# Softplus by one ScalarE function, a match-replace gate and a new first pair in a fused scan and expert kernel

## What was changed

Softplus becomes one ScalarE activation from PSUM into `dt_u`, in a table of its own, so a chunk loads four tables where it loaded two; the steps `log1p_exp`, `correction` and `softplus_sum` are gone. `times_dt` and `set_far` go from VectorE to GpSimd for all chunks but the first. The gate finds the two largest exponentials, replaces them by 0 in a copy (`match_replace`) and takes the difference. All experts are weighed by ScalarE and added by GpSimd. The first unit's u goes by TensorE into PSUM, is multiplied by B from there, and is scanned in two halves; the first eight units come in another order. The last scan writes PSUM. The slots of all jobs are set anew, the ring of decays has 4 places, and decays are issued 3 units ahead.

```diff
-DEC_RING, HS_RING, HC_RING, YSC_RING = 3, 3, 4, 2
+DEC_RING, HS_RING, HC_RING, YSC_RING = 4, 3, 4, 2
-PRE_JOBS = ["tr", "xc0", "xc1", "dt", "x0", "v0", "B", "x1", "v1", "d0", "d1", "tn", "u0", "u1", "e0", "e1", "m0a"]
+PRE_JOBS = ["tr", "xc0", "xc1", "dt", "tn", "v0", "v1", "B0", "e0", "B1", "e1"]
+FIRST = [(0, 0), (1, 0), (0, 1), (1, 1), (2, 0), (2, 1), (3, 0), (3, 1)]
...
-LEAD = 2
+LEAD = 3
-DVE_EXPERTS = [20, 30, 31]
+DVE_EXPERTS = []
...
@@ gpsimd
+        def times_dt(eng, k, b):
+            wait_emptied(eng, f"v{b}", k)
+            wait_silu(eng, "xc", k, b)
+            eng.tensor_tensor(dt_u[:, b, 1, :], dt_u[:, b, 0, :], xc[:, k % 2, b], ALU.mult).then_inc(u_done, 1)
...
+            def gate_scores(k):
+                pool.tensor_tensor(gw[:, :, :], gex[:, :, 0:EXPERTS], grest[:, :, 0:EXPERTS], ALU.subtract)\
+                    .then_inc(gate_pool, 1)
...
+                pool.tensor_tensor(score[:, k % 2], gw[:, :, :], grs[:, :, None].to_broadcast([P, TPC, EXPERTS]), ALU.mult)\
...
@@ scalar
+                if job == ("v0" if k > 0 else "dt"):
+                    act.preload_act_table_set("softplus")
...
                 elif job in ("v0", "v1"):
-                    act.activation(ev[:, b, :], src[:, :], ACT.Abs, bias=cols[:, V_BDT + b:V_BDT + b + 1])\
-                        .then_inc(abs_done, 1)
-                    ins = act.activation(rl[:, b, :], src[:, :], ACT.Relu, bias=cols[:, V_BDT + b:V_BDT + b + 1])
+                    for pair in range(b * HALF_PAIRS, (b + 1) * HALF_PAIRS) if k > 0 else ():
+                        wait_replicas(act, k - 1, pair)
+                    ins = act.activation(dt_u[:, b, 0, :], src[:, :], ACT.Softplus, bias=cols[:, V_BDT + b:V_BDT + b + 1])
...
+                if job == "v1":
+                    act.preload_act_table_set("exp_and_others")
...
@@ vector
+                for i in range(TPC):
+                    ins = dve.match_replace(grest[:, i, :], gtop[:, i, :], gex[:, i, :], 0.0)
...
+            def first_unit(i):
+                dve.wait_ge(u_spread, i + 1)
+                wait_emptied(dve, "B", 0)
+                dve.tensor_tensor(pdbu[:, i, :], pdbu[:, 2 + i, :], B_first[:, 0, :], ALU.mult).then_inc(first_done if i == 0 else dbu_done, 1)
+                dve.wait_ge(*((first_done if i == 0 else dbu_done), 1))
+                dve.wait_ge(decay_done, 2 * i + 1)
+                ins = dve.tensor_tensor_scan(hs[:, 0, i, :], dec[:, 0, i, :], pdbu[:, i, :], 0.0, ALU.mult, ALU.add)
...
+                states = pdbu[:, 0:2] if n == UNITS - 1 else hs[:, n % HS_RING]
...
-                    dve.tensor_tensor(hc[:, n % HC_RING, :, t], hs[:, n % HS_RING, :, t],
+                    dve.tensor_tensor(hc[:, n % HC_RING, :, t], pdbu[:, 0:2, t],
...
@@ tensor
+            def spread_u(i):
+                pe.wait_ge(u_done, 1)
+                pe.matmul(pdbu[:, 2 + i, :], copies(i), dt_u[:, 0, 1, :], start=True, stop=True).then_inc(u_spread, 1)
```

More of the change, by code:

```diff
@@ L16 @@
 EXPERTS, HID = 8, 256
+TOP = 2
+PADS = EXPERTS - TOP
 EPS = 1e-5
@@ L81 @@
 }, {
-    "gate_y": [23, 37], "last_table": [35],
+    "gate_y": [22, 34], "last_table": [45],
 }]
 START = {
-    "second": [1], "gate": [1, 2, 3, 4, 5, 5, 5, 5, 6, 7, 8, 8, 9, 9, 10], "gate_e": [0], "gate_p": [2, 7, 8],
-    "third": [12],
-}
-AHEAD = [2, 3, 1, 2, 2, 2, 2, 2, 1, 2, 1, 2, 3, 4, 2, 3, 3, 2, 3, 1, 4, 3, 2, 2, 2, 2, 3, 1, 2, 2, 2, 0]
-LEAD = 2
+    "second": [1], "gate": [1, 1, 2, 2, 3, 3, 4, 5, 6, 6, 7, 7, 10], "gate_e": [0], "gate_p": [7], "third": [7],
+}
+AHEAD = [2, 9, 5, 2, 3, 2, 2, 3, 2, 2, 4, 3, 3, 4, 3, 4, 1, 2, 2, 3, 3, 6, 2, 4, 3, 3, 2, 1, 2, 3, 2, 2]
@@ L90 @@
+LEAD = 3
 LAG = 7
-DVE_EXPERTS = [20, 30, 31]
+DVE_EXPERTS = []
 AUX = 3
+FIRST_B = 2
 BUSY = {"row": 3, "tr": 2, "xc1": 2}
 THIRDS, PIECE = 3, CH * STATES // P
-OWN = {"o"} | {f"{a}{i}" for a in "xdue" for i in range(2)} | {f"y{e}" for e in range(EXPERTS)} | {f"m{e}{b}" for e in range(EXPERTS) for b in "ab"}
+OWN = {"o"} | {f"{a}{i}" for a in "e" for i in range(2)} | {f"y{e}" for e in range(EXPERTS)} | {f"m{e}{b}" for e in range(EXPERTS) for b in "ab"}
 SLOTS = {n: [(j, 0) for j in EARLY[n]] for n in EARLY}
@@ L99 @@
     for n, jobs in TABLE[c].items():
-        SLOTS.setdefault(HALF * c + n, []).extend((j, c if j in OWN else c + 1) for j in jobs)
-for m in range(1, UNITS // HALF_PAIRS):
+        SLOTS.setdefault(HALF * c + n, []).extend((j, c if j in OWN else c + 1) for job in jobs
+                                                  for j in (("v0", "v1") if job == "v" else (job,)))
+for m in range(FIRST_B, UNITS // HALF_PAIRS):
     SLOTS.setdefault(4 * m - AHEAD[m], []).insert(0, ("B", m))
 SLOTS = {n: SLOTS[n] for n in sorted(SLOTS)}
-JOBS = [(j, 0) for j in PRE_JOBS] + [(j, k) for n in SLOTS for j, k in SLOTS[n] if j[-1] != "<"]
+PRE = [("B", int(j[1])) if j[0] == "B" else (j, 0) for j in PRE_JOBS]
+JOBS = PRE + [(j, k) for n in SLOTS for j, k in SLOTS[n] if j[-1] != "<"]
 STARTED = {(j[:-1], k) for n in SLOTS for j, k in SLOTS[n] if j[-1] == "<"}
@@ L110, in place @@
     k, b = n // PER_CHUNK, n // PER_HALF % DB
+    if n < PER_HALF:
+        return k, *FIRST[n]
     return k, n // HALF_PAIRS % QUADS, HALF_PAIRS * b + n % HALF_PAIRS
 def by_dve(job, k):
-    return job in ("gl", "o") or (job, k) in (("xc0", 0), ("v0", 0)) or job[0] == "y" and EXPERTS * k + int(job[1]) in DVE_EXPERTS
+    return job in ("gl", "o") or (job, k) in (("xc0", 0), ("B", 0)) or job[0] == "y" and EXPERTS * k + int(job[1]) in DVE_EXPERTS
 def at_slot(n):
@@ L126 @@
 END_SLOT = max(max(SLOTS), CHUNKS * HALF + LAG)
-GATE_STEPS = 8
-GATE_POOL = 5
+GATE_STEPS = 6
+GATE_POOL = 2
 def steps_at(n, name):
@@ L200, in mamba_moe @@
         off_r = sb("off_r", [P, TILES])
-        one = sb("one", [P, 1])
         gmx = sb("gmx", [P, TPC])
         glc = sb("glc", [P, TPC, EXPERTS])
[L204 to L210, removed]
+        gex = sb("gex", [P, TPC, EXPERTS + PADS])
+        gtop = sb("gtop", [P, TPC, EXPERTS])
+        gvs = sb("gvs", [P, TPC, EXPERTS])
+        grest = sb("grest", [P, TPC, EXPERTS + PADS])
         gs2 = sb("gs2", [P, TPC])
-        gvn = sb("gvn", [P, TPC, 2])
-        goh = sb("goh", [P, 2, TPC, EXPERTS])
         grs = sb("grs", [P, TPC])
-        gw = sb("gw", [P, 2, TPC, EXPERTS])
+        gw = sb("gw", [P, TPC, EXPERTS])
         score = sb("score", [P, 2, TPC, EXPERTS])
@@ L278, in mamba_moe @@
         ov_dram = out.rearrange("b (h p) d -> p (b h) d", p=P)
-        order_a = [job for job in JOBS if not by_dve(*job) and (job[0] != "B" or job[1] == 0)]
+        order_a = [job for job in JOBS if not by_dve(*job) and (job[0] != "B" or job[1] < FIRST_B)]
         order_v = [job for job in JOBS if by_dve(*job)]
@@ L291, in wait_emptied @@
         def wait_emptied(eng, job, k):
-            if job == "B" and k > 0:
+            if job == "B" and k >= FIRST_B:
                 eng.wait_ge(dbu_done, HALF_PAIRS * (k + 1))
@@ L408, in _ @@
             for k in range(CHUNKS):
+                if k == 0:
+                    fetch_rows(0)
+                    repeat_dt_u(0, 1)
                 repeat_C(k)
@@ L438, in times_C, with set_far @@
                               ALU.mult).then_inc(hc_last if n == UNITS - 1 else hc_done, 1)
[L440 to L448, removed]
-            wait_emptied(eng, f"v{b}", k)
-            eng.tensor_tensor(dt_u[:, b, 0, :], lg1p[:, b, :], rl[:, b, :], ALU.add).then_inc(dt_done, 1)
+        def times_dt(eng, k, b):
+            wait_emptied(eng, f"v{b}", k)
+            wait_silu(eng, "xc", k, b)
+            eng.tensor_tensor(dt_u[:, b, 1, :], dt_u[:, b, 0, :], xc[:, k % 2, b], ALU.mult).then_inc(u_done, 1)
+        def set_far(eng, k, b):
+            eng.wait_ge(u_done, DB * k + b + 1)
+            eng.memset(dt_u[:, b, 0, 0:CH:SEQ], FAR).then_inc(far_done, 1)
         @block.gpsimd
@@ L460, in _ @@
                                base=0, pattern=[[-1, P]], channel_multiplier=1).then_inc(consts, 1)
-            for e in range(EXPERTS):
-                pool.memset(iota8[:, :, e:e + 1], float(e)).then_inc(consts, 1)
-            pool.memset(one[:, :], 1.0).then_inc(ones, 1)
+            pool.memset(gex[:, :, EXPERTS:], -1.0).then_inc(padded, 1)
+            pool.memset(gtop[:, :, TOP:], -1.0).then_inc(padded, 1)
             pool.memset(ones_sq[:, :], 1.0).then_inc(row_set, 1)
-            pool.memset(dec[:, 0, :, 0:CH:SEQ], 0.0).then_inc(zeroed, 1)
             def first_roots():
@@ L580, in _ @@
             selectors()
-            wait_emptied(pool, "B", 0)
-            for i in range(2):
-                wait_emptied(pool, f"x{i}", 0)
-                pool.tensor_tensor(xB[:, i], xB[:, i], B_first, ALU.mult).then_inc(xB_done, 1)
             pool.wait_ge(far_done, 1)
@@ L594, in _ @@
                     times_C(pool, n // 2)
-                for k, b in steps_at(n, "sum_dt"):
-                    softplus_sum(pool, k, b)
-                for k, i in steps_at(n, "gate_p"):
```

(170 more changed lines are left out.)

136 lines of the change are left out of this document (45 added, 91 removed), and 30 rows, old and new, of the table TABLE.

## The program it belongs to

```python
xn = layernorm(x)
# branch 1: selective scan over 256 channels x 16 states
xc = silu(conv(rmsnorm(xn) @ W_in)); z = ...
dt, Bm, Cm = split(xc @ W_x)
dt = softplus(dt @ W_dt + b_dt)
h[t] = exp(dt * A) * h[t-1] + (dt * xc) * Bm      # A = -exp(A_log)
y = sum_s(h * Cm) + D_skip * xc
s = xn + (y * silu(z)) @ W_out
# branch 2: experts
p = softmax(xn @ Wg); v, i = top_k(p, 2); score = onehot(i) * v / sum(v)
g = silu(sum_e(score[e] * (relu(xn @ W1[e] + b1[e]) @ W2[e] + b2[e])))
out = x + s * g
```

## The kernel as it stood

| what | before |
|---|---|
| time, median of 3 runs (lowest to highest) | 289.54 us (288.85 to 291.62) |
| span of the profiled execution | 288.3 us |
| VectorE (DVE) busy | 264.4 us, 92% |
| TensorE (PE) busy | 262.9 us, 91% |
| GpSimd (POOL) busy | 241.5 us, 84% |
| ScalarE (ACT) busy | 227.4 us, 79% |
| products with C on GpSimd, 63 | 148.6 us, 2372 ns each |
| decays on ScalarE, 126 | 86.8 us, 724 ns each |
| ScalarE table loads, 9 | 1283 ns each |
| softplus sums on GpSimd, 12 | 15.2 us, 1270 ns each |
| experts weighed by VectorE, 3 (12 operations) | 3.4 us |
| of these behind the last scan (8 operations, from 279.35 us on) | 2.33 us |
| gate on VectorE: sum, reciprocal, comparison | 0.7, 0.7, 1.2 us |
| gate on VectorE: index search, 16 times | 3.5 us with its loads |

### Its profile

How to read it: one execution, slowest core, us unless ns; L and a number is a source line. 1 busy time by engine, 2 the same in 40 slices (tenths; PEclk the granted TensorE clock), 3 DMA queues, 4 the chain that set the end, 5 groups by cost and what they waited for, 6 DMA issues and landing times. The chain is left out here.

```text
span 288.3 us, 4291 instructions
## 1 busy us (share of the span) xinstructions
PE 262.9 (91%) x1239; PEld 134.3 (47%) x1239; DVE 264.4 (92%) x322; ACT 227.4 (79%) x444; POOL 241.5 (84%) x204
## 2 busy tenths in 40 slices
PE   6999989789999999789999999579999999997991
PEld 3533434344646453127564634126456555553461
DVE  5699999829999999998999996999999999999994
ACT  1487895999978877998998966999986875895830
POOL 5408996758999996768999999899999997999784
PEclk9999999999999999979999999999999999999997
DMA  6939761033048005725084007551067940000002
GB/s 175 287 109 200 156 160 43 7 103 58 7 93 189 14 0 127 164 58 103 7 182 114 0 2 163 129 138 24 7 147 184 208 119 2 0 0 2 2 1 73
DMA packets 18631, 25.65 MB, mean 89 GB/s; under 512 B 6456, under 2 KB 11951, under 8 KB 18608
## 3 DMA queue, kind: packets, MB, share of 16 engines
q1 hardware_dynamic: 17986, 24.71, 36.6%
q0 software_dynamic: 192, 0.52, 0.8%
q10 hardware_dynamic: 430, 0.14, 0.2%
HBM read 8.13 MB, written 1.31 MB: 33 GB/s over the span
## 5 line engine op out<-in xcount | busy, mean ns | idle before, releaser
L437 POOL TENSOR_TENSOR hc<-hs,Ct 128x1024 f32<-128x1024 f32 x63 | 148.6, 2372 | 10.9 <-DVE hs L990 10.8
L990 DVE TENSOR_TENSOR_SCAN hs<-dec,pdbu 128x1024 f32<-128x1024 f32 x64 | 144.1, 2274 | 0.9 <-ACT dec L636 0.4
L636 ACT ACTIVATE dec<-rep,negA 128x512 f32<-128x512 f32 x126 | 86.8, 724 | 4.1 <-DVE hs L990 2.4
L976 DVE TENSOR_TENSOR pdbu<-rep,px 128x1024 f32<-128x1024 f32 x62 | 73.5, 1217 | 7.6 <-PE px L1228 5.7
L1271 PEld LDWEIGHTS px<-w,hT 128*128 128x128 f32 x512 | 59.8, 192 | 14.7 <-ACT hT L770 6.1
L1265 PE MATMUL px<-xnT,w 128*128 128x512 f32 x128 | 64.3, 617 | 2.2 <-ACT ysc L759 1.1
L1271 PE MATMUL px<-w,hT 128*128 128x128 f32 x512 | 63.3, 278 | 1.5 <-ACT hT L770 1.1
L770 ACT ACTIVATE hT<-px,cols 128x512 f32<-128x512 f32 x64 | 43.7, 694 | 6.1 <-PE px L1265 6.0
L576 POOL TENSOR_TENSOR acc<-acc,ysc 128x512 f32<-128x512 f32 x29 | 38.6, 1332 | 6.1 <-ACT ysc L759 5.9
L759 ACT ACTIVATE ysc<-px,score 128x128 f32<-128x128 f32 x116 | 32.9, 368 | 13.3 <-PE px L1271 13.1
L1143 PE MATMUL py<-hc,rsel 128*32 128x512 f32 x252 | 36.7, 619 | 0.0
(11 more groups left out here) (184 smaller groups left out, 290.9 us busy)
## 6 DMA issues: line engine op xcount, KB each, us to landing
rep<-dt_u SPq DMA_DIRECT2D x116, 128.0 KB, 2.4
Ct<-bc_rows SPq DMA_DIRECT2D x16, 256.0 KB, 4.9
w<-in_L_ffn_W SPq DMA_DIRECT2D x1, 1024.0 KB
x_sb<-in_L_attn_x SPq DMA_DIRECT2D x1, 768.0 KB, 5.5
out<-xn SPq DMA_DIRECT2D x3, 256.0 KB, 2.7
rep<-dt_u POOLq DMA_DIRECT2D x4, 128.0 KB, 3.7
win<-in_L_attn_W_in SPq DMA_DIRECT2D x1, 256.0 KB, 2.9
bc_rows<-dtp SPq DMA_DIRECT2D x4, 64.0 KB, 1.9
```

What stands on the lines that cost most here:

```text
L437: eng.tensor_tensor(hc[:, n % HC_RING], hs[:, n % HS_RING], Ct[:, k % 2, j:j + 1, :].to_broadcast([P, 2, CH]), ALU.mult).then_inc(hc_last ...
L636: act.activation(dec[:, n % DEC_RING, i, :], rep[:, q, 0, :], ACT.Exp, scale=negA[:, q, j:j + 1])\
L976: dve.tensor_tensor(pdbu[:, at:at + 2, :], rep[:, 2 * pair:2 * pair + 2, 1, :], B[:, None, :].to_broadcast([P, 2, CH]), ALU.mult).then_inc ...
L990: dve.tensor_tensor_scan(hs[:, n % HS_RING].rearrange("p b t -> p (b t)"), dec[:, n % DEC_RING].rearrange("p b t -> p (b t)"), pdbu[:, at: ...
```

## A guess before measuring

VectorE was taken to bound the kernel, busy 264.4 of 288.3 us. Savings of 12.8 us steady, 4 and 2.1 at the start and 1 at the end made 20 us; 60%, 12 us, gave 277.5 us, range 272 to 283.5.

## Timing with the edit

Faster: a run takes 3.9% less time than it did.

The changed kernel takes 278.37 us (median of 4, 277.72 to 280.8) against 289.91 us before (median of 4, 288.85 to 291.62). The ratio is 0.9613, 95% interval 0.9556 to 0.967, so 11.5 us or 3.9% faster. The profiled span went from 288.3 to 275.9 us.

What follows compares the result with a forecast made beforehand.

Steps and rivals of the forecast that it cites:

- VectorE bounds the kernel, so work taken from it is gained: Stretch of scans: VectorE, busy 264.4 of 288.3 us, sets the time; work taken from it gains 12.8 us.
- GpSimd trades two sums for one product: Softplus and dt work: GpSimd gives up two softplus sums a block and takes one product; no separate gain stated.
- The start, forecast as 4 us up to the first scan and 2.1 for the second block's softplus: Start: first half scan near 22.3 instead of 26.29, 4 us; second block's correction and sums go, 2.1 us.
- The end, forecast as 1 us: End: the product with C, two halves of 1262 ns, falls by about 1 us when it reads PSUM.
- the weighed experts hidden: Last chunk: 2.3 of the experts' 3.4 us lie behind the last scan while TensorE works; only 1.1 counts.
- The rival of late decays behind six more table loads: ScalarE's six more table loads make decays late, costing scans 15.4 us: 293 us; 0.04 for slower by over 1%.
- The discount to 60% of 20 us: Whole sum: TensorE and GpSimd were busier than VectorE from 140 to 180 us, so 12 of 20 us counted.

## Afterwards

### Why the prediction came out where it did

The forecast was 277.5 us with a range of 272 to 283.5; 278.37 was measured. The size was met, but the step that carried it failed, so that the number came so near is in part luck.

**Failed: VectorE bounds the kernel, so work taken from it is gained.** The bookkeeping was right: between first and last scan VectorE's busy time fell by 12.1 us (237.4 to 225.4). But in the old order such work is worth next to nothing. In the kernel before, cutting VectorE's corrections and dt products to 8 of 512 columns took 4.2 us off VectorE and gave a ratio of 0.9976 (0.9941 to 1.0011). All the new work put in the old slots, decays two ahead, took 290.81 us, ratio 1.0008 (0.9979 to 1.0037): the same work as in the changed kernel, and VectorE idle for 27.3 us of the stretch instead of 15.3, with 12.4 us of waits for TensorE's spread of B where the changed kernel has 6.6. The prediction read a 92% busy share as a bound. Nor does waiting least make one: before, VectorE idled 13.2 us between first and last scan and TensorE 16.3.

**The main cause of the gain is the removed work together with the slots set anew for it and the decays issued three units ahead.** With the new work in place only that corner is fast: old slots and two ahead 290.8 us, old slots and three ahead 290.6, new slots and two ahead 291.9, new slots and three ahead 278.4. The traces show what each does. Before its products with B VectorE waited 16.9 and 17.6 us with the old slots (two and three ahead), 8.8 and 9.3 with the new ones; for decays its scans waited 4.2 and 0.0 us with the old slots, 15.0 and 0.0 with the new ones. So the new slots shorten the wait for B, and the third decay ahead removes the wait for decays. The prediction left slots and depth out of its sum. Nor does the order do it with VectorE loaded more than before: with 17.8 us of operations that nothing waits for put on VectorE in the new order (241.1 us busy between first and last scan, 237.4 before) the kernel took 291.9 us. In that order VectorE's time does count: these pads made the scans' stretch 14.7 us longer, and dt products put back on VectorE, 7.9 us more work, 7.7 us longer. So VectorE comes near a bound only where the other engines' queues are laid so that its inputs are there. Whether TensorE holds the pace beside it is not shown: it was busy for 230.0 us of the changed kernel's 240.7, and no run changed its work alone. Which of the new slots matter was not taken apart. Among those moved are TensorE's spreads of B, from the third on 2.8 slots ahead of their use on the mean instead of 2.1 (`AHEAD`); that this is what shortened the wait for B was not tried.

**GpSimd trades two sums for one product.** As said (15.2 us of sums became 7.6 us of products), but no gain of its own: moving those products to VectorE took them off GpSimd and the kernel became 6.6 us slower. GpSimd isn't free either: nine operations that nothing waits for, 9.4 us together, put on GpSimd in the changed kernel cost 5.2 us.

**The start, forecast as 4 us up to the first scan and 2.1 for the second block's softplus.** The first half scan was put at 22.3 us and came at 23.27, since VectorE waited 1.28 us for TensorE's spread of u. The start gave 3.0 us; what the second block saved lies in the stretch of scans.

**The end, forecast as 1 us.** The last product with C fell from 2 x 1262 to 2 x 686 ns, as said. Still the tail became 0.6 us longer. The chain of ScalarE and GpSimd in the changed kernel's tail, read from its timeline:

```profile
264.32 1.15 ACT L723 ACTIVATE ysc<-px,score 128x128 f32<-128x128 f32 x4 [2.21 <-PE px L1176]
265.48 1.28 ACT L779 ACT_TABLE_LOAD   x1
265.61 1.28 POOL L560 TENSOR_TENSOR acc<-acc,ysc 128x512 f32<-128x512 f32 x1 [1.14 <-ACT ysc L723]
266.78 1.15 ACT L623 ACTIVATE acc<-acc 128x512 f32<-128x512 f32 x2
267.49 1.27 POOL L542 TENSOR_TENSOR xn<-xn,acc 128x512 f32<-128x512 f32 x1 [0.60 <-ACT acc L623]
...
271.68 0.86 DVE L976 TENSOR_TENSOR xn<-xn,acc 128x256 f32<-128x256 f32 x1 [2.41 <-POOL xn L592]
```

The last expert now goes through ScalarE and GpSimd, the table load comes behind it, and GpSimd finishes the chunk before only then, so VectorE waits 2.41 us at the end. The prediction called the weighed experts hidden and did not ask who does them afterwards. This is read from the trace, not tried.

**The rival of late decays behind six more table loads.** Its mechanism is real: with the changed kernel's slots and decays issued two units ahead instead of three VectorE waited 15.0 us for them in seven waits, up to 4.1 us behind a table load, two softplus passes and a load, and the kernel took 291.9 us (the rival said 293). The loads were eight more, not six (17 against 9), since the start took two as well. The change keeps it off with its third decay ahead.

**The discount to 60% of 20 us.** It gave 12 us, near the 11.5 measured, by luck: it was meant for limits on TensorE and GpSimd, and it stood on a sum whose terms, in the old order, are worth next to nothing.

### What to carry to other kernels

Where four engines are each busy for 79% to 92% and run fixed queues, a busy share doesn't tell what removed work is worth: cut the work in the old order first and see whether it comes back as waits, as it did here. Slots, depth of prefetch and work were one setting here; set the slots anew after each change of the work, and judge a change only then. When a step becomes one ScalarE function with a table of its own, count the time in which ScalarE makes nothing else (3.9 us here) and let its other products run ahead by that much.

### What the runs showed of the hardware that I had not expected

The same VectorE operation of 128x512 with two SBUF inputs took from 661 to 2655 ns. It was put into the changed kernel 15 times as a pad that nothing waits for. All 15 (shortest, median and longest in ns), and two of them with GpSimd's work around them (timeline):

```profile
L1020 DVE SCALAR_TENSOR_TENSOR pad<-win x15: 661/967/2655, 33.0 to 216.1; 128x512 f32<-128x512 f32 x15
```

```profile
84.68 5.12 POOL L441 TENSOR_TENSOR hc<-hs,Ct 128x1024 f32<-128x1024 f32 x2
85.26 2.33 DVE L1020 SCALAR_TENSOR_TENSOR pad<-win 128x512 f32<-128x512 f32 x1
...
120.68 2.38 POOL L441 TENSOR_TENSOR hc<-hs,Ct 128x1024 f32<-128x1024 f32 x1 [2.67 <-DVE hs L928]
...
123.82 0.68 DVE L1020 SCALAR_TENSOR_TENSOR pad<-win 128x512 f32<-128x512 f32 x1
...
125.13 1.27 POOL L563 TENSOR_TENSOR acc<-acc,ysc 128x512 f32<-128x512 f32 x1 [2.07 <-ACT ysc L726]
```

With GpSimd idle it took 0.68 us; begun while GpSimd multiplied two SBUF tensors, 2.33 us. The six dt products put on VectorE in another run took some 1430 ns each (10.0 us for all eight less 1.4 for the two at the start), where the two at the start took 680. The Trainium skill, "SBUF — State Buffer", Who interferes with whom, says that a VectorE operation with two SBUF inputs contends with a GpSimd operation that reads SBUF, since its second input comes through an interface that the two share, and that the shared ports are an exclusive lock; the two pads agree. So work of that kind moved to VectorE beside a busy GpSimd costs more than its own length. The last product with C fits too: with both inputs in SBUF its halves took 1262 ns on the mean, and GpSimd worked beside both; with one input in PSUM they took 686 ns, though GpSimd's product ran from 262.11 to 264.47 us and the first half began at 264.00.
